# A graph network of four layers: layer 2's source values as a column of a product, its rows and maximum spread by TensorE

## The diff under test

W2 gets a second extra column, so that one product gives `wh`, the target value and the source value of each row. The products with `w_src` go away, and so do the four small copies of `d_col`; one copy takes both columns of all four blocks to `ds_col`, and one copy takes the four blocks of `wh`.

At the start of layer 2 the maximum over partitions is made by one matmul of a broadcast column with the identity and a reduction over PSUM, in place of GpSimd's reduction. The source values go through their shift, exponential and scale as 32 columns; TensorE then spreads them to rows, four matmuls a quad, and ScalarE copies the 512 columns of each quad to `s_row`. The extra column of `V` is written once for all blocks. The values' high part is written by the multiplication itself, in float16, and the low part is one operation on VectorE that multiplies again and subtracts.

```diff
-    later = [("W1", K, D), ("W2", K, D + 1), ("Wv", K, D), ("Wqk", K, D)]
+    later = [("W1", K, D), ("W2", K, D + 2), ("Wv", K, D), ("Wqk", K, D)]
...
     # aggregate, ScalarE, first group
                     def make(q):
-                        act.wait_ge(dve_v.sem, dve_v.at(q, "relu"))
-                        nc.scalar.activation(gam(q), gam(q), ACT.Exp, scale=slope - 1.0
-                                             ).then_inc(act_v.sem, act_v.one("gam"))
-                        for r in range(R):
-                            act.wait_ge(dve_v.sem, dve_v.before(q, "lo", r))
-                            t = q * R + r
-                            nc.scalar.mul(v32[:, r, 0:D], wh[:, t * D:(t + 1) * D], vprime[:, t:t + 1])
-                            nc.scalar.copy(v32[:, r, D:D + 1], vprime[:, t:t + 1]
-                                           ).then_inc(act_v.sem, act_v.one("v32", r))
-                        for r in range(R):
-                            act.wait_ge(act_v.sem, act_v.at(q, "v32", r))
-                            nc.scalar.copy(v_row(V, 0, q * R + r), v32[:, r, :]
-                                           ).then_inc(act_v.sem, act_v.one("hi", r))
+                        if q + 1 < Q:
+                            gam_row(q + 1)     # waits, then copies bank[4 + (q+1) % R] to s_row
+                        for t in range(q * R, q * R + R):
+                            nc.scalar.mul(v_row(V, 0, t, D), wh[:, t * D:(t + 1) * D], vprime[:, t:t + 1]
+                                          ).then_inc(v_hi.sem, 1)
...
     # aggregate, VectorE, first group
-                            for r in range(R):
-                                dve.wait_ge(act_v.sem, act_v.at(q, "hi", r))
-                                nc.vector.tensor_tensor(v_row(V, 1, q * R + r), v32[:, r, :],
-                                                        v_row(V, 0, q * R + r), ALU.subtract
-                                                        ).then_inc(dve_v.sem, dve_v.one("lo", r))
-                    def make(q):
-                        nc.vector.tensor_scalar(gam(q), gam(q), dmax[:, 0:1], 0.0, ALU.add, ALU.max
-                                                ).then_inc(dve_v.sem, dve_v.one("relu"))
-                        dve.wait_ge(act_v.sem, act_v.at(q, "gam"))
-                        nc.vector.tensor_scalar(gam(q), gam(q), PSCALE, None, ALU.mult
-                                                ).then_inc(dve_v.sem, dve_v.one("scaled"))
+                            for t in range(q * R, q * R + R):
+                                dve.wait_ge(v_hi.sem, v_hi.upto(t))
+                                nc.vector.scalar_tensor_tensor(
+                                    out=v_row(V, 1, t, D), in0=wh[:, t * D:(t + 1) * D], scalar=vprime[:, t:t + 1],
+                                    in1=v_row(V, 0, t, D), op0=ALU.mult, op1=ALU.subtract).then_inc(v_lo.sem, 1)
...
     # aggregate, GpSimd and VectorE, start of layer 2
-                        nc.gpsimd.partition_all_reduce(dmax[:, 0:1], red[:, :], P, RMAX).then_inc(pre_s.sem, 1)
+                        nc.vector.tensor_reduce(red[:, :], ds_col[:, :, 0], AX_X, ALU.max).then_inc(reded.sem, 1)
+                        dve.wait_ge(d_spread.sem, d_spread.upto(0))
+                        nc.vector.tensor_reduce(dmax[:, 0:1], bank[4][:, 0:P], AX_X, ALU.max).then_inc(dmaxed.sem, 1)
...
+                        nc.vector.tensor_scalar(gam[:, :], ds_col[:, :, 1], dmax[:, 0:1], 0.0, ALU.add, ALU.max
+                                                ).then_inc(lifted.sem, 1)
...
     # aggregate, TensorE, start and first group of layer 2
+                    def gam_rows(q):
+                        if q >= R:
+                            pe.wait_ge(gam_rowed.sem, gam_rowed.upto(q - R))
+                        for r in range(R):
+                            t = q * R + r
+                            last = nc.tensor.matmul(bank[4 + q % R][:, r * P:(r + 1) * P],
+                                                    gam[:, t:t + 1].broadcast_to([P, P]), ident[:, :],
+                                                    start=True, stop=True)
+                        last.then_inc(gam_spread.sem, 1)
+                    def make(q):
+                        if 1 <= q <= Q - R:
+                            gam_rows(q + R - 1)
+                    if weighted:
+                        pe.wait_ge(reded.sem, reded.upto(0))
+                        nc.tensor.matmul(bank[4][:, 0:P], red[:, 0:1].broadcast_to([P, P]), ident[:, :],
+                                         start=True, stop=True).then_inc(d_spread.sem, 1)
+                        pe.wait_ge(gam_s.sem, gam_s.upto(0))
+                        for q in range(R):
+                            gam_rows(q)
...
     # finish_layer1, ScalarE
-                    act.wait_ge(pe_s.sem, pe_s.at(g, "srow"))
-                    nc.scalar.copy(s_row[:, ds(g * GW, GW)], bank[4][:, :]
-                                   ).then_inc(act_s.sem, act_s.one("srow"))
-                    for r in range(R):
-                        act.wait_ge(pe_s.sem, pe_s.at(g, "wh", r))
-                        nc.scalar.copy(wh[:, ds(g * (R * D) + r * D, D)], bank[(5, 6, 7, 4)[r]][:, 0:D]
-                                       ).then_inc(act_s.sem, act_s.one("wh", r))
+                    act.wait_ge(dve_s.sem, dve_s.at(g, "ds"))
+                    nc.scalar.copy(wh[:, ds(g * (R * D), R * D)].rearrange("p (r n) -> p r n", r=R), psum[:, 4:8, 0:D]
+                                   ).then_inc(act_s.sem, act_s.one("wh"))
...
     # finish_layer1, VectorE
-                    for r in range(R):
-                        dve.wait_ge(act_s.sem, act_s.at(g, "wh", r))
-                        nc.vector.tensor_copy(d_col[:, ds(g * R + r, 1)], bank[(5, 6, 7, 4)[r]][:, D:D + 1]
-                                              ).then_inc(dve_s.sem, dve_s.one("d", r))
+                    dve.wait_ge(pe_s.sem, pe_s.at(g, "wh", R - 1))
+                    nc.vector.tensor_copy(ds_col[:, ds(g * R, R), :], psum[:, 4:8, D:D + 2]
+                                          ).then_inc(dve_s.sem, dve_s.one("ds"))
...
     # finish_layer1, TensorE
-                    source_rows(pe, hT, bank[4]).then_inc(pe_s.sem, pe_s.one("srow"))
                     for r in range(R):
-                        if r == R - 1:
-                            pe.wait_ge(act_s.sem, act_s.at(g, "srow"))
-                        products(pe, bank[(5, 6, 7, 4)[r]][:, 0:D + 1],
+                        products(pe, bank[4 + r][:, 0:D + 2],
                                  [(cols(hT, k, r), w("W2", k)) for k in range(K)]
                                  ).then_inc(pe_s.sem, pe_s.one("wh", r))
```

More of the change, by code:

```diff
@@ L29 @@
 AX_X = mybir.AxisListType.X
-RMAX = bass.bass_isa.ReduceOp.max
 ds = bass.ds
@@ L142, in build @@
         pe_q, act_q, dve_q = (Steps(sem(n)) for n in ("pe_quad_done", "act_quad_done", "dve_quad_done"))
-        pre_s, act_v, dve_v = (Steps(sem(n)) for n in ("bounds_done", "act_values_done", "dve_values_done"))
-        steps = (pe_s, act_s, dve_s, pool_s, pe_q, act_q, dve_q, pre_s, act_v, dve_v)
+        steps = (pe_s, act_s, dve_s, pool_s, pe_q, act_q, dve_q)
         s_xin = sem("x_loaded")
@@ L160, in build @@
         Dcol = sb(top, "Dcol", [P, 1], F32)
-        d_col = sb(top, "d_col", [P, T], F32)
         omega = sb(top, "omega", [P, T], F32)
@@ L196, in products @@
             return last
[L198 to L202, removed]
         def v_row(V, part, t, n=D + 1):
@@ L230, in four_rows, with v_column @@
             return t[:, 0:R * D].rearrange("p (r n) -> p r n", r=R)
-        def v_column(part):
-            return VA[:, part * (T * VW):(part + 1) * (T * VW)].rearrange("p (t w) -> p t w", w=VW)[:, :, D]
+        def v_column(V, part):
+            return V[:, part * (T * VW):(part + 1) * (T * VW)].rearrange("p (t w) -> p t w", w=VW)[:, :, D]
         front = ExitStack()
@@ L961, in _ @@
                     act.wait_ge(v_x.sem, v_x.upto(0))
-                    nc.scalar.copy(v_column(0), vprime[:, :]).then_inc(v_col.sem, 1)
+                    nc.scalar.copy(v_column(VA, 0), vprime[:, :]).then_inc(v_col.sem, 1)
                     gam_row(0)
@@ L1277, in _ @@
                     dve.wait_ge(v_col.sem, v_col.upto(0))
-                    nc.vector.tensor_tensor(v_column(1), vprime[:, :], v_column(0), ALU.subtract).then_inc(v_col.sem, 1)
+                    nc.vector.tensor_tensor(v_column(VA, 1), vprime[:, :], v_column(VA, 0), ALU.subtract).then_inc(v_col.sem, 1)
                     dve.wait_ge(s_col, 16 * col_loads)
@@ L1631, in build @@
         w_gate = [w_gates[:, i * sizes[1]:(i + 1) * sizes[1]] for i in range(2)]
-        w_src = sb(top, "w_src", [P, K, 2, P], F16)
         s_row = sb(top, "s_row", [P, N], F32)
+        ds_col = sb(top, "ds_col", [P, T, 2], F32)
         stored = [0]
@@ L1692, in aggregate @@
                     pl = sb(mem, "pl", [P, 2 * R, GW], F16)
```

(95 more changed lines are left out.)

1 line of the change is left out of this document (removed).

## The computation

```python
h = jnp.maximum(_layernorm(x), 0.0)
x = x + (einsum('ij,jf->if', a, h) / deg) @ W1.T + b      # layer 1, a = (adj == 1)

h = jnp.maximum(_layernorm(x), 0.0) @ W2                  # layer 2
e = (h @ a[:256, 0])[:, None] + (h @ a[256:, 0])[None, :] # e_src + e_dst
e = jnp.where(e > 0, e, 0.01 * e)
attention = softmax(jnp.where(adj > 0, e, -1e12), axis=1)
x = x + elu(attention @ h)
```

## Baseline

| what | before |
|---|---|
| time, median of 3 | 2480.36 us |
| profiled execution, its own time | 2478.31 us |
| its span in the trace | 2476.3 us |
| TensorE matmul busy | 2253.7 us, 91% |
| VectorE busy | 1820.4 us, 74% |
| ScalarE busy | 1391.7 us, 56% |
| GpSimd busy | 112.3 us, 5% |
| mean granted TensorE clock | 0.968 |

### Its profile

One profiled execution on the slowest core, in us unless ns is written; L12 is line 12 of the kernel. 1 busy time (PEld: TensorE's weight loads), 2 busy tenths in 40 slices (PEclk: granted clock), 3 DMA queues, 4 the chain that ended last, 5 costly groups with the idle time before them and its releaser, 6 DMA issues. The chain is left out here.

```text
span 2476.3 us, 46007 instructions
## 1 busy us (share of the span) xinstructions
PE 2253.7 (91%) x17162; PEld 1703.9 (69%) x17162; DVE 1820.4 (74%) x2933; ACT 1391.7 (56%) x2226; POOL 112.3 (5%) x125
## 2 busy tenths in 40 slices
PE   5799999999999975999957898999799999999998
PEld 4677777767777644888846777777446666666667
DVE  6967879788797742211238989999598988998896
ACT  6655465564655634666646545554345655565555
POOL 2000001010010100000000000000000000000000
PEclk9899999999999987999989999999899999999999
DMA  7544141441411002222211212212210111111000
GB/s 174 106 60 59 37 77 48 76 67 43 78 43 48 31 35 98 80 81 89 76 39 42 66 60 71 65 64 67 74 43 27 52 52 33 46 49 51 26 31 27
DMA packets 63223, 147.78 MB, mean 60 GB/s; under 512 B 10055, under 2 KB 14810, under 8 KB 62045
## 3 DMA queue, kind: packets, MB, share of 16 engines
q1 hardware_dynamic: 56749, 111.62, 14.3%
q0 software_dynamic: 5760, 33.56, 8.2%
q10 hardware_dynamic: 560, 0.52, 0.1%
HBM read 170.82 MB, written 41.96 MB: 86 GB/s over the span
## 5 line engine op out<-in xcount | busy, mean ns | idle before, releaser
L1886 PE MATMUL bank<-VB,ph 128*128 128x257 f16 x2048 | 519.5, 278 | 98.5 <-DVE VB L1830 32.9
L1887 PE MATMUL bank<-VB,ph 128*128 128x257 f16 x2048 | 518.1, 278 | 0.0
L195 PE MATMUL bank<-s_row,kT_hi 128*128 128x512 f16 x1024 | 305.8, 380 | 8.2 <-DMA s_row<-qT_d 6.3
L1886 PEld LDWEIGHTS bank<-VB,ph 128*128 128x128 f16 x2048 | 203.0, 99 | 142.4 <-DVE pl L1825 56.0
L1890 PE MATMUL bank<-VB,pl 128*128 128x257 f16 x1024 | 288.5, 282 | 0.0
L1398 PE MATMUL bank<-VA,ph 128*128 128x257 f16 x1024 | 280.7, 274 | 6.9 <-DVE VA L1068 6.9
L2524 PE MATMUL bank<-VA,ph 128*128 128x257 f16 x1024 | 280.7, 274 | 3.0 <-ACT w_later_hi L2385 2.4
L1399 PE MATMUL bank<-VA,ph 128*128 128x257 f16 x1024 | 280.4, 274 | 0.0
L1400 PE MATMUL bank<-VA,pl 128*128 128x257 f16 x1024 | 280.3, 274 | 0.0
L2526 PE MATMUL bank<-VA,pl 128*128 128x257 f16 x1024 | 280.2, 274 | 0.0
L2525 PE MATMUL bank<-VA,ph 128*128 128x257 f16 x1024 | 280.1, 274 | 0.0
(11 more groups left out here) (336 smaller groups left out, 4640.8 us busy)
## 6 DMA issues: line engine op xcount, KB each, us to landing
mask<-mask_d SPq DMA_DIRECT2D x256, 256.0 KB, 2.8
mask_d<-in_adj POOLq DMA_DIRECT2D x8, 2048.0 KB, 23.3
xg<-x SPq DMA_DIRECT2D x16, 512.0 KB, 4.3
x<-xo POOLq DMA_DIRECT2D x16, 512.0 KB, 2.9
xg<-in_x SPq DMA_DIRECT2D x8, 512.0 KB, 12.4
w_d<-wr SPq DMA_DIRECT2D x8, 512.0 KB, 2.6
f<-w_d SPq DMA_DIRECT2D x8, 512.0 KB, 14.1
x<-xg SPq DMA_DIRECT2D x8, 512.0 KB, 3.9
```

The source lines that it names most:

```text
L195: last = nc.tensor.matmul(out_ap, st, mv, start=(i == 0), stop=(i == len(todo) - 1))
L1886: nc.tensor.matmul(acc, p_hi, v_at(V, 0, t), start=first, stop=False)
L1887: last = nc.tensor.matmul(acc, p_hi, v_at(V, 1, t), start=False, stop=final and not weighted)
```

## On the chip

The kernel now needs 1.2% less time.

| what | before | after |
|---|---|---|
| time, median of 4 | 2481.62 us (2479.92 to 2483.59) | 2450.01 us (2448.81 to 2451.2) |
| ratio | | 0.9877, 95% interval 0.9864 to 0.9889 |
| profiled execution, its own time | 2478.31 us | 2449.79 us |
| its span | 2476.3 us | 2448.1 us |
| TensorE, VectorE, ScalarE busy | 2253.7, 1820.4, 1391.7 us | 2246.1, 1810.1, 1372.0 us |

What follows compares the result with a forecast made beforehand. TensorE was taken to bound layer 1 and VectorE layer 2's first group, with a wait for GpSimd's maximum between; 9 + 6 + 13.5 = 28.5 us saved gave 2452 us, range 2445 to 2462.

Steps and rivals of the forecast that it cites:

- Layer 1, 9 us forecast: Layer 1's loop: six 128x512 products fewer per row group, 1.27 us of TensorE issue, seven of eight groups, about 9 us.
- ScalarE's one large copy: ScalarE's copies become one larger copy behind the last product, which was expected to hide.
- a chain of eight short steps: Between the layers: spread, PSUM reduction, exponentials, row spread and copy take about 5 us of 10.2 us, 5 us saved.
- 1 us for the last group's products: Before layer 2: the last group's products start earlier, 1 us more saved.
- Layer 2's first group, 13.5 us forecast: VectorE limits; a quad falls from 8.64 to about 6.9 us, 1.7 us for each of eight quads, 13.5 us.
- the wait of 0.50 us a quad for `ph`: Layer 2's first group: VectorE's wait for ph mostly goes, since ScalarE drops four copies per quad; no separate size given.
- The way to the other side: Layer 2's first group: TensorE at half clock outlasts VectorE by some 3.5 us a quad, near 2494 us; slower: 0.03.

## Review

### Why the prediction was right

The kernel became 31.6 us faster by the medians (2481.62 to 2450.01 us, ratio 0.9877), 28.2 us by the spans of the two traces; 28.5 us and 2452 us had been forecast. Two other sets of runs of the kernel before had medians of 2479.09 and 2478.45 us, so some 3 us of the 31.6 are the spread between such sets. The main cause is that in two stretches the change took work from the engine that set the pace: 13.8 us in layer 2's first group, where VectorE did, and 9.05 us in layer 1, where TensorE did. A third, 6.2 us, is mostly a wait for GpSimd's maximum between the layers, during which TensorE and VectorE had nothing to do.

- Layer 1, 9 us forecast from six matmuls of about 0.21 us in each of seven periods: 9.05 us measured. The period went from 38.40 to 37.11 us, and when six such products were put back alone, without the copy and the wait that had gone with them, it was 38.40 us again, and the kernel lay 21.7 us under its runs of before instead of 31.6. The issue time of the products is the whole of the period's gain. ScalarE's one large copy was hidden in these periods as expected: TensorE's idle time ahead of the value matmuls was 4.4 us in 210 us before and 4.5 us after.
- Between the layers, 5 us forecast by guessing a chain of eight short steps, and 1 us for the last group's products: 6.18 and 0.60 us. The forecast expected ScalarE's large copy to hide; behind the last group it did not, for the first reduction came 0.32 us after the end of that copy of 1.01 us. With GpSimd's maximum put back alone, the stretch from the first reduction to the first p tile (10.19 us before) went from 4.01 to 11.12 us, 0.92 us of it a longer wait for the first source row, spread at a granted clock of 0.60 instead of 1.00. So 4.01 us is a good case: with TensorE's maximum kept, and another part undone, the stretch took 4.42 us (six products put back) and 4.98 us (values in two steps), both with the rows spread at 0.57. The Trainium skill, "GPSIMD Engine Reference", section 4.1, names GpSimd as the engine for a reduction along partitions; for one column of 128 values the runs show otherwise, 1.09 us from the first reduction to the use of the maximum by TensorE's spread and VectorE's reduction over PSUM against 7.0 to 7.7 us by GpSimd.
- Layer 2's first group, 13.5 us forecast from a quad of 6.9 us in place of 8.64, eight times (8.64 less 6.9, eight times, is 13.9): the stretch gave 13.78 us. That it came so close is partly luck. The quad fell further, to 6.65 us, so by 1.99 us; but only seven quads gained, for the eighth had no row of a next quad to finish before the change either, and went from 7.08 to 7.19 us. VectorE is without a gap there, so the quad is the sum of its operations, 2.65 us of p, 2.41 of p's low parts and 1.59 of the values' low parts between starts.
- The step of the forecast that named a cause loosely is the wait of 0.50 us a quad for `ph`, put down to ScalarE's four copies that went away. Two runs show that either part of the change removes it, one about half and the other all: with the values in two steps and all else changed the quad was 6.72 us, with 0.23 us of wait left; with the values changed alone, on the kernel before, it was 8.29 us, with none left. So all but the values is worth 1.92 us of a quad (8.64 to 6.72), and the values 0.35 us alone and 0.07 us on top of it. On top of it they also gave about 1.5 us once, in the first quad, in an execution that spread the rows at a clock of 0.57. The two are not to be added. The kernel with the values' part alone was not faster (ratio 1.0000, 0.9987 to 1.0014).
- The way to the other side, TensorE at half clock and outlasting VectorE, did not come: the granted clock was 1.00 in seven of the eight quads, where before it had been 0.50 in the first and 0.85 to 0.94 in the others. Only the second quad shows 0.74, and VectorE had no wait there either. What kept the clock up is not shown.
- Not forecast: 1.23 us lost before layer 1's first statistics. Layer 0 ended 0.8 us earlier and the first matmuls of layer 1 started at 955.5 us in both traces, but the clock rose about 2.5 us later, as the section below shows. The loss belongs to this execution and not to the change: from layer 0's end to those statistics 68.66 us passed, against 66.61 us before and 66.51 to 66.55 us in three of the experiments' kernels, whose code up to there is the changed kernel's.

### What to carry to other kernels

Cut the span at events that both traces have, and cost each part of a change by the engine that limits its own stretch: here busy time fell by under 11 us on each of the two limiting engines and the span by 28. Where one lane of a vector is spread and then transformed, transform the column of 32 first and spread afterwards by TensorE; the passes over 512 columns then leave the limiting engine, and here about half of a wait on another went with them. Two edits that remove the same wait give it once, so try each alone and each undone before adding their gains.

### What the runs showed of the hardware

GpSimd's reduction of 128x1 over partitions kept VectorE waiting 7.28, 7.09 and 7.49 us in three kernels, the last with a call of the same operation 326 us earlier, and 6.93 and 6.76 us in two executions of a fourth, the kernel before with the values' part changed alone. The Trainium skill, "GPSIMD Engine Reference", section 2.1, says that the first call into freshly loaded code pays about 6 us more; the repeated call was no cheaper, so in this kernel that is not what the 7 us are, unless the code was fetched anew in between, which no run tells.

TensorE's granted clock differs between executions at the same place. Windows of one microsecond at the start of layer 1, before and then after (start:end, length, busy us of TensorE with its matmul count, of its weight loads, VectorE, ScalarE and GpSimd, and last the clock, the DMA share and GB/s):

```profile
957.00:958.00 1.00, 1.00 (x6) 0.74 (x5) 0.00 (x0) 1.00 (x4) 0.00 (x0) 0.50 0.00 0
958.00:959.00 1.00, 1.00 (x10) 0.80 (x8) 0.00 (x0) 1.00 (x3) 0.00 (x0) 0.81 0.74 211
959.00:960.00 1.00, 1.00 (x12) 0.88 (x10) 0.00 (x0) 0.08 (x1) 0.00 (x0) 1.00 0.14 51
```

```profile
959.00:960.00 1.00, 1.00 (x7) 0.68 (x6) 0.00 (x0) 0.04 (x1) 0.00 (x0) 0.50 0.18 68
960.00:961.00 1.00, 1.00 (x7) 0.72 (x6) 0.00 (x0) 0.00 (x0) 0.00 (x0) 0.53 0.77 213
961.00:962.00 1.00, 1.00 (x12) 0.94 (x10) 0.00 (x0) 0.00 (x0) 0.00 (x0) 1.00 0.13 49
```

Both had idled for some 27 us and then began at 955.5 us; one rose from 1.2 to 2.4 GHz within the microsecond from 958 us, the other just before 961 us, and seven matmuls a microsecond became twelve. The Trainium skill, "TensorE: Matmul & The Clock Gate", section "What's actually happening", says that the point of the rise isn't tied to the work's start and varies from run to run; the two traces agree, with some 2.5 us between them. The price is the size of a small edit: layer 1's last group took 28.61 us at a clock of 1.00 and 30.27 us at 0.93 with the same matmuls, the first 32 records of row-spreading matmuls 3.84 us at 1.00 and 6.52 us at 0.57, and ten executions of one kernel lay between 2474.33 us (clock 0.968) and 2486.73 us (0.965). One execution says little of a change of a few microseconds here; the stretch in the trace says more.
